# Second attention of a four-layer kernel: score products on 32 rows each, shifts written by the maximum itself, one ring of three PSUM banks

**Trace summary.** One profiled execution on the slowest core, in us unless ns is written; L12 is line 12 of the kernel. 1 busy time (PEld: TensorE's weight loads), 2 busy tenths in 40 slices (PEclk: granted clock), 3 DMA queues, 4 the chain that ended last, 5 costly groups with the idle time before them and its releaser, 6 DMA issues.

```text
span 328.2 us, 4320 instructions; the slowest of 8 cores (320.4 to 328.2 us)
## 1 busy us (share of the span) xinstructions
PE 279.5 (85%) x1487; PEld 188.2 (57%) x1491; DVE 246.4 (75%) x467; ACT 186.0 (57%) x359; POOL 135.9 (41%) x112
## 2 busy tenths in 40 slices
PE   6867365768999999994199999999899999899993
PEld 2546255456767776672167777744545444368773
DVE  6995967888888852589997776769888882465885
ACT  2271254446878852394065787158666677529860
POOL 5599999970020000749980052199600000042101
PEclk9796876979999999998559999999999999999999
DMA  7511344456600078000000000000000000000000
GB/s 159 178 32 32 78 103 105 102 153 153 190 2 1 3 186 261 3 2 0 0 0 0 0 2 0 1 2 0 0 1 2 0 2 0 0 3 0 1 2 32
DMA packets 10906, 14.69 MB, mean 45 GB/s; under 512 B 3162, under 2 KB 4596, under 8 KB 10884
## 3 DMA queue, kind: packets, MB, share of 16 engines
q1 hardware_dynamic: 10852, 14.35, 16.7%
q0 software_dynamic: 32, 0.07, 0.2%
HBM read 9.43 MB, written 0.26 MB: 30 GB/s over the span
## 4 chain that ended last, share of the span: by engine, by line
PE 64%; DVE 26%; ACT 5%; POOL 2%; issue 1%; DMA 1%; POOLq 0%; DVEq 0%
DVE pb L1349 8%; PE ps L664 7%; PE ps L570 7%; PE ps L571 6%; PE ps L572 6%; PE ps L927 5%; PE ps L673 5%; PE ps L938 5%; PE ps L901 3%; PE ps L648 3%; PE ps L649 3%; ACT kst L1180 2%; DVE lo L1333 2%; PE ps L683 2%; DVE st L1242 2%; DVE hidl L1429 2%
## 5 line engine op out<-in xcount | busy, mean ns | idle before, releaser
L406 POOL TENSOR_TENSOR rstd<-mv,neghalf 128x2 f32<-128x2 f32 x16 | 11.4, 712 | 123.9 <-DVE mv L1251 123.2
L1083 ACT ACTIVATE pb<-ps,nm 128x128 f32<-128x128 f32 (+1 forms) x64 | 33.5, 530 | 38.6 <-DVE nm L1340 38.5
L1429 DVE TENSOR_TENSOR hidl<-hid,hidh 128x1024 fp32r<-128x1024 f32 x26 | 37.2, 1442 | 19.3 <-ACT hidh L1149 19.1
L1554 DVE TENSOR_REDUCE nm<-ps 128x2 f32<-128x1024 f32 x32 | 38.0, 1219 | 7.3 <-PE ps L901 6.6
L1204 ACT ACTIVATE pt<-ps 128x512 f32<-128x512 f32 x64 | 34.3, 597 | 15.3 <-PE ps L927 15.1
L1340 DVE TENSOR_REDUCE nm<-ps 128x1 f32<-128x128 f32 (+1 forms) x64 | 29.5, 484 | 16.6 <-PE ps L649 16.4
L1349 DVE TENSOR_SCALAR pb<-pb,rsum 128x128 f32<-128x128 f32 (+1 forms) x64 | 39.0, 670 | 0.6
L664 PE MATMUL ps<-ident,pb 128*128 128x128 f32 x160 | 23.8, 303 | 17.6 <-DVE pb L1349 17.6
L664 PEld LDWEIGHTS ps<-ident,pb 128*128 128x128 f32 x160 | 19.7, 155 | 22.2 <-DVE pb L1349 21.3
L1145 ACT ACTIVATE hid<-ps,f0b 128x512 f32<-128x512 f32 x36 | 23.4, 680 | 11.5 <-PE ps L572 11.5
L1149 ACT ACTIVATE hidh<-hid 128x1024 fp32r<-128x1024 f32 x26 | 27.6, 1061 | 0.8
(11 more groups left out here) (269 smaller groups left out, 697.5 us busy)
## 6 DMA issues: line engine op xcount, KB each, us to landing
f0w<-f0w SPq DMA_DIRECT2D x12, 256.0 KB, 5.5
f1w<-f1w SPq DMA_DIRECT2D x8, 256.0 KB, 8.2
qs<-hi SPq DMA_DIRECT2D x24, 64.0 KB, 2.0
qs<-lo SPq DMA_DIRECT2D x24, 64.0 KB, 2.0
f0w_late<-f0w SPq DMA_DIRECT2D x6, 256.0 KB, 5.1
ks<-hi SPq DMA_DIRECT2D x12, 64.0 KB, 2.0
ks<-lo SPq DMA_DIRECT2D x12, 64.0 KB, 2.0
wo<-wo SPq DMA_DIRECT2D x1, 512.0 KB, 7.7
```

The costliest lines, as they stand in the source:

```text
L1083: act.activation(pb[:, h % 2, SEG[i]:SEG[i] + n], ps[:, i, 0:n], ACT.Exp, bias=nm[:, u % 8:u % 8 + 1], accum_out=sums[:, h % 2, i:i + 1]). ...
L1429: dve.tensor_tensor(hidl[:, e % 2, two, :], hid[:, e % 2, two, :], hidh[:, e % 2, two, :].bitcast(F32), ALU.subtract).then_inc(f_lo[k], 1)
L1554: dve.tensor_reduce(nm1[:, i, n, 2 * pair:2 * pair + 2], ps[:, 2 * (m % 2):2 * (m % 2) + 2, :], AX_X, ALU.max, negate=True).then_inc(c_nm, 1)
```

**Timings so far.**

| what | value |
| --- | --- |
| median of three executions | 328.14 us (327.2 to 329.67) |
| span of the profiled execution, slowest core | 328.2 us |
| spans of the 8 cores | 320.4 to 328.2 us |
| busy, whole span: PE, DVE, ACT, POOL | 279.5, 246.4, 186.0, 135.9 us |
| 32 reductions to maxima (DVE L1554) | 38.0 us, 1219 ns each |
| 64 exponentials (ACT L1204) | 34.3 us, 597 ns each |
| 64 score products for the maxima (PE L901) | 19.8 us, 417 ns each |
| 64 score products for the exponentials (PE L927) | 22.1 us, 431 ns each |

**Task.**

```python
def _L1_attn_ref(x, w_Q, w_K, w_V):
    # 16 heads of 8 channels, no mask; T = 512, E = 128
    q = (x @ w_Q).reshape(Bs, Ts, H, HD).transpose(0, 2, 1, 3)
    ...
    scores = jnp.einsum('bhtd,bhsd->bhts', q, k) / jnp.sqrt(jnp.asarray(HD, x.dtype))
    probs = jax.nn.softmax(scores, axis=-1)
    attn = jnp.einsum('bhts,bhsd->bhtd', probs, v)
    return attn.transpose(0, 2, 1, 3).reshape(Bs, Ts, H * HD)
```

**Change tried.** Queries and keys of four heads stay stacked in one tile (`kst` shrinks from 16 tiles to 4, and its memset goes), and each head's score products read only its own 32 rows, two heads on two different row groups one after the other. A step of the maxima now is one pair of heads and one block of queries, a pair's four blocks in a row. The reduction writes its result straight, rounded, to the place from which TensorE turns it (`nmw`, now 192 columns for each block and group, whose memset waits until the layer's input is normalised). TensorE adds the queries to it in PSUM, and ACT copies the half of a pair of heads out, so that shifted queries are made for each pair instead of for four heads. The stacked operands, the shifted queries and the second product's tiles share one ring of three banks (4, 5, 6) that ACT alone empties. The sums are copied out by ACT, except for the last group. The maxima run six steps ahead of the exponentials. In the diff, "..." also stands for removed lines that the listing above shows.

```diff
-STEPS = NB * 4 // 2
-TILES = NB * 4
-QUADS = TILES // 4
-MAXIMA = [min(STEPS + 3 + 2 * (q + 1), NQ * STEPS) for q in range(NQ * QUADS)]
-LAST = (NQ - 1) * TILES
-PRING = 8
+PAIRS = 2 * NQ
+CSTEPS = NB * PAIRS
+AHEAD = 6
+RING = 3
+PRING = 16
...
-        kst = at(f0w_at, "kst", [P, H1, T], F32R)
+        kst = sb("kst", [P, NQ, T], F32R)
         vs = sb("vs", [P, NB, H1, D1 + 1])
-        pt1 = sb("pt1", [P, PRING, T])
+        pt1 = at(f0w_at, "pt1", [P, PRING, T])
         zt = sb("zt", [P, NQ, T])
         att = sb("att", [P, NB, C])
-        nmw = sb("nmw", [P, NB, P], F32R)
+        nmw = sb("nmw", [P, NQ, NB, 3 * 64], F32R)
...
+        def stack_slot(u):
+            return u
+        def shift_slot(u):
+            return STACKS + (2 * (NB * u - 1) + u if u else 0)
+        def exp_slot(e, j):
+            return STACKS + 2 * e + j + min(PAIRS, 1 + (e + 1) // NB)
+        def ring_bank(slot):
+            return 4 + slot % RING
...
-            pool.wait_ge(f_y["b"], DIRECT)
-            pool.memset(kst[:].bitcast(F32), 0.0).then_inc(const, 1)
             power("bo")
             power("ci")
+            pool.wait_ge(xn_ready, 6)
+            pool.memset(nmw[:].bitcast(F32), 0.0).then_inc(const, 1)
             pool.memset(vs[:, :, :, D1:D1 + 1], 1.0).then_inc(const, 1)
-            pool.memset(nmw[:].bitcast(F32), 0.0).then_inc(const, 1)
...
             def c_max_scores(m):
...
+                n, pair, i = m // (2 * NB), m // NB % 2, m % NB
+                if m == 0:
+                    pe.wait_ge(c_copied, 2)
+                elif m % (2 * NB) == 0:
+                    pe.wait_ge(c_drained, stack_slot(2 * n - 1) + 1)
                 if m >= 2:
                     pe.wait_ge(c_nm, m - 1)
                 for s in range(2):
-                    last = pe.matmul(ps[:, 2 * (m % 2) + s, :], qst[:, n, i * P:i * P + P],
-                                     kst[:, 4 * n + 2 * pair + s, :], start=True, stop=True)
+                    rows = slice(32 * (2 * pair + s), 32 * (2 * pair + s) + 32)
+                    last = pe.matmul(ps[:, 2 * (m % 2) + s, :], qst[rows, n, i * P:i * P + P], kst[rows, n, :],
+                                     start=True, stop=True)
                 last.then_inc(c_s1, 1)
-            def c_with_maxima(n):
-                if n == 0:
-                    pe.wait_ge(c_copied, q_copied(NQ - 1))
-                else:
-                    pe.wait_ge(c_qm, n)
-                pe.wait_ge(c_nmw, n + 1)
+            def c_shifted_queries(u):
+                n, columns, slot = u // 2, slice(64 * (u % 2), 64 * (u % 2) + P), shift_slot(u)
+                pe.wait_ge(c_drained, slot - RING + 1)
+                pe.wait_ge(c_nm, NB * (u + 1))
+                bank = ring_bank(slot)
+                pe.matmul(ps[:, bank, :], identr[:], qst[:, n, :], start=True, stop=False)
                 for t in range(NB):
...
+                    last = pe.matmul(ps[:, bank, t * P:t * P + P], nmw[:, n, t, columns], identr[:], start=False,
+                                     stop=(t == NB - 1))
+                last.then_inc(c_filled, 1)
+            def c_exp_scores(e):
+                n, pair, kb = e // (2 * NB), e // NB % 2, e % NB
+                if kb == 0:
+                    pe.wait_ge(c_drained, shift_slot(e // NB) + 1)
+                for j in range(2):
+                    g = 2 * pair + j
+                    rows = slice(32 * g, 32 * g + 32)
+                    slot = exp_slot(e, j)
+                    pe.wait_ge(c_drained, slot - RING + 1)
+                    pe.matmul(ps[:, ring_bank(slot), :], kst[rows, n, kb * P:kb * P + P], qmt[rows, n, :],
+                              start=True, stop=True).then_inc(c_filled, 1)
+            def c_weighted_values(n, kb):
+                if n == 0 and kb == 0:
+                    pe.wait_ge(c_v, 1)
+                elif kb == 0:
+                    pe.wait_ge(c_z, n)
+                pe.wait_ge(c_drained, exp_slot(2 * NB * n + NB + kb, 1) + 1)
+                for g in range(4):
+                    tile = 2 * (2 * NB * n + NB * (g // 2) + kb) + g % 2
+                    last = pe.matmul(ps[32 * g:32 * g + D1 + 1, 7, :], vs[:, kb, 4 * n + g, :],
+                                     pt1[:, tile % PRING, :], start=(kb == 0), stop=(kb == NB - 1),
+                                     skip_group_check=True)
+                last.then_inc(c_pv, 1)
...
+            c_later_stack(0)
+            c_later_stack(1)
+            c_max_scores(0)
+            c_max_scores(1)
             keep_warm(7, 2)
...
+            c_later_stack(2)
+            c_max_scores(2)
+            c_later_stack(3)
+            keep_warm(7, 2)
+            for t in range(NB):
+                last = pe.matmul(ps[:, 7, t * P:t * P + P], xt[:, t * P:t * P + P], w1v[:], start=True, stop=True)
+            last.then_inc(c_v_ps, 1)
+            c_max_scores(3)
+            c_later_stack(4)
+            c_max_scores(4)
+            c_later_stack(5)
+            c_max_scores(5)
+            c_shifted_queries(0)
+            for e in range(CSTEPS):
+                c_exp_scores(e)
+                if e + AHEAD < CSTEPS:
+                    c_max_scores(e + AHEAD)
+                if e % NB == NB - 2 and e // NB + 1 < PAIRS:
+                    c_shifted_queries(e // NB + 1)
+                n, v = e // (2 * NB), e % (2 * NB)
+                if v == 5:
+                    c_weighted_values(n, 0)
+                if v == 6 and n == NQ - 1:
+                    c_weighted_values(n, 1)
+                if v == 7:
+                    c_weighted_values(n, 2 if n == NQ - 1 else 1)
+                if n >= 1 and v == 0:
+                    c_weighted_values(n - 1, 2)
+                if n >= 1 and v == 2:
+                    c_weighted_values(n - 1, 3)
+                if n == NQ - 1 and v in (3, 4):
+                    c_back(v - 3)
             c_back(NQ - 2)
-            for g in range(4):
-                c_weighted_values(NQ * TILES - 4 + g)
+            c_weighted_values(NQ - 1, 3)
...
-            for m in range(NQ * TILES):
-                act.wait_ge(c_s2, m + 1)
-                if m >= PRING:
-                    act.wait_ge(c_pv, m - PRING + 1)
-                act.activation(pt1[:, m % PRING, :], ps[:, exp_bank(m), :], ACT.Exp, scale=SC1).then_inc(c_exp, 1)
+            def c_stack(n, keys, bank):
+                if keys:
+                    return act.activation(kst[:, n, :], ps[:, bank, :], ACT.Identity, bias=ones_at[:])
+                return act.activation(qst[:, n, :], ps[:, bank, :], ACT.Copy)
+            def c_later_stack(u):
+                slot = stack_slot(u)
+                act.wait_ge(c_filled, slot + 1)
+                c_stack(1 + u // 2, 1 - u % 2, ring_bank(slot)).then_inc(c_drained, 1)
+            def c_shifted_queries(u):
+                n, rows, slot = u // 2, slice(64 * (u % 2), 64 * (u % 2) + 64), shift_slot(u)
+                act.wait_ge(c_filled, slot + 1)
+                act.activation(qmt[rows, n, :], ps[rows, ring_bank(slot), :], ACT.Copy).then_inc(c_drained, 1)
+            def c_exponentials(e):
+                n, kb = e // (2 * NB), e % NB
+                if e >= 2 * NB:
+                    act.wait_ge(c_pv, NB * (n - 1) + kb + 1)
+                for j in range(2):
+                    slot = exp_slot(e, j)
+                    act.wait_ge(c_filled, slot + 1)
+                    act.activation(pt1[:, (2 * e + j) % PRING, :], ps[:, ring_bank(slot), :], ACT.Exp,
+                                   scale=SC1).then_inc(c_drained, 1)
+            def c_sums(n):
+                act.wait_ge(c_pv, NB * (n + 1))
+                act.activation(zt[:, n, :], ps[:, 7, :], ACT.Copy).then_inc(c_z, 1)
+            for keys, bank in ((1, 6), (0, 1)):
+                act.wait_ge(c_stack_ps, 2 - keys)
+                c_stack(0, keys, bank).then_inc(c_copied, 1)
+            for u in range(4):
+                c_later_stack(u)
+            act.wait_ge(c_v_ps, 1)
+            act.activation(vs[:, :, :, 0:D1].rearrange("p t h d -> p (t h) d"),
+                           ps[:, 7, :].rearrange("p (t d) -> p t d", d=D1), ACT.Copy).then_inc(c_v, 1)
+            for u in range(4, STACKS):
+                c_later_stack(u)
+            c_shifted_queries(0)
+            for e in range(CSTEPS):
+                if e % NB == NB - 1 and e // NB + 1 < PAIRS:
+                    c_shifted_queries(e // NB + 1)
+                c_exponentials(e)
+                if e >= 2 * NB and e % (2 * NB) == 3:
+                    c_sums(e // (2 * NB) - 1)
...
             def c_maxima(m):
-                n, v = m // STEPS, m % STEPS
-                i, pair = v // 2, v % 2
+                n, pair, i = m // (2 * NB), m // NB % 2, m % NB
+                shifts = nmw[:].rearrange("p n t (g r) -> p n t g r", r=32)
                 dve.wait_ge(c_s1, m + 1)
...
```

(90 more changed lines are left out.)

**Outcome.** Change in run time: +2.8%.

The changed kernel takes 339.4 us (median of 4, 336.2 to 350.1), the kernel before 328.4 us in the same comparison; the ratio is 1.0278, with an interval of 1.0231 to 1.0325. Ratios leave out executions in a slower state of the chip, in which some cores show a lower clock whatever the kernel (here the one of 350.1 us), so 1.0278 isn't 339.4 divided by 328.4. The profiled execution of the changed kernel took 336.2 us, with a span of 334.4 us on its slowest core and 326.4 to 334.4 us on the eight.

A forecast was written before the change was run, and what follows sets the result against it. ACT was to bound the second attention: exponentials from about 228.6 us plus four groups of 11.4 us end at 274.2 us instead of 282.7 us, 8.5 us off the path, so 319.5 us, range 314 to 326.

The forecast's parts named there:

- The first shifted queries, and with them the first exponentials, come 6 to 7 us earlier: Start of second attention: shifted queries wait for four maxima, not eight, coming about 7 us after the first reduction, not 13.6.
- the sum: Second attention: exponentials from about 228.6 us plus four groups of 11.4 us end at 274.2 us, against 282.7 us before.
- Pairs of score products overlap on two row groups: In the 45 us of second-attention rounds, each pair of score products can overlap, as value products already do on column groups.
- Four heads take 11.4 us each time: Second-attention rounds: ACT's exponentials and copies take about 10.2 us per four heads, plus 1 to 1.5 us for ring waits.
- The strongest way to the other side: Second attention: narrower products halve TensorE's clock, groups take some 16 us, kernel about 338 us; slower by over 1%: chance 0.08.
- Stages before and after stay: Outside the second attention: stages before and after, with the tail, unchanged, so 8.5 us off the path gives 319.5 us.

**Why the prediction was wrong.**

The forecast was 319.5 us, 8.5 us faster than the 328 us of before; the kernel came out 2.8% slower (ratio 1.0278, median 339.4 us). Main cause: score products that read 32 rows instead of 128 take TensorE's granted clock down. In the attention stage the changed kernel had a mean clock of 0.73 to 0.81 where the kernel before had 1.00, and the stage took 72.4 to 77.0 us where it had taken 66.8 us. With the old order and only the rows cut, seven cores of eight in the profiled execution fell to 0.58 or 0.59 and the kernel took 351.6 us (ratio 1.0666); with the new order and the rows put back to 128 all eight stood at 1.00.

Point by point:

- *The first shifted queries, and with them the first exponentials, come 6 to 7 us earlier.* Right by the distance from the first reduction: 7.9 us on the slowest core (221.1 to 229.0 us), against 14.2 us before (221.6 to 235.8 us), 6.3 us less. But the first reduction itself came 5.2 us into the stage instead of 4.5 us, so the stage gained 5.6 us by it; and the sum took 7.2 us (from 235.8 to 228.6 us).
- *Pairs of score products overlap on two row groups.* Right as a mechanism: at 246.07 and 246.08 us all four of a step start together. What the forecast left out is what this does to the clock.
- *Four heads take 11.4 us each time, because ACT is the busiest (10.2 us) and the ring adds 1 to 1.5 us.* This is the step of the sum that failed, twice. At full clock the changed kernel needed 12.8 us from one group to the next: ACT waited 2.7 us for exponential tiles in that group, nearly all of it behind the four groups of value products, each of which holds TensorE for 0.98 us, while a ring of three banks holds at most three exponentials of 0.52 us each. The term was mis-sized by about 1.4 us a group, four times. With every score product on 128 rows and at full clock, cutting the value products to a quarter of their columns took 9.4 us off the stage. Whether the length of one piece or the sum of TensorE's time is what costs there isn't settled. Then the half clock came on top: the exponential phase, 46.8 us before and 51.3 us in the new order at full clock, took 58 to 63 us.
- *The strongest way to the other side is a clock that drops to half, at 338 us.* That is what happened: the ratio of 1.0278 puts the kernel at 337.6 us. The price came out in part by luck, since the forecast had the half clock all through and groups of 16 us, while the clock was at half for only a part of the stage (a mean of 0.73 to 0.81) and the phase of 58 to 63 us makes 14.5 to 16 us a group. The error was its weight of 0.08. The rows told against counting on the clock: before, TensorE had its full clock with 59.7 of 61 us busy and 15 dummy products in the stage; the change kept 8 of these and took work out of TensorE, on a stage where by the forecast itself ACT was to set the pace. The forecast's reason, too little work for TensorE, isn't shown either: with products of 128 rows it kept the clock through a stretch with 3.37 of 4.5 us busy, and with products of 32 rows and a dummy in every step it lost it behind 4.05 of 4.5 us.
- *Stages before and after stay.* Right: behind the last sums all kernels take 44.2 to 44.5 us.

Would the forecast have held at full clock? No. With dummy products only in the gaps where TensorE waited, four cores of the profiled execution kept 1.00 and their stage took 66.5 us, about the 66.8 us of before. The timed ratio was 0.9996 (0.9922 to 1.007), but for the two shortest of twelve executions alone; the others took 332.3 to 351.3 us. On the four cores at full clock the exponentials began 13.8 us into the stage instead of 18.8 us, which gained 5.0 us, and their phase took 51.3 us instead of 46.8 us, which gave 4.5 us back. The forecast had 7.2 us for the first and a phase of 45.6 us. The clock cost 6 to 10 us beyond that. The Trainium skill, "TensorEngine Tiling (Array Packing)", PSUM Bottleneck, says that tiling speeds up TensorE and not the reading of PSUM; the trace agrees, as an exponential, which reads PSUM, took 597 ns before and 605 ns with products that ran four at once.

Open: what in the engine's work decides the fall. The busy share of the profile doesn't tell it: 95% busy stood at half clock for 70 us, and 3.37 of 4.5 us busy kept the full one. Open too is whether shorter pieces of value products or a larger ring would make the new order faster than the old one; neither was run.

**What to carry to other kernels.**

Before you pack small products on row groups, ask who sets the pace of the stage. If it is the engines that empty PSUM, TensorE's saved time gains nothing, and the granted clock may halve and slow the products that weren't packed too (here those with the values, from 0.98 to 1.83 us a group). Read the clock by stretch and by core before you read anything else, and if you add filler products, put them into gaps that TensorE has anyway (here they gave the full clock to four cores of eight in the best of twelve executions, and fillers in every step made things worse). In a ring, compare the longest thing that TensorE does in one piece with what the ring holds for the engine that empties it.

**What was not expected of the hardware.**

- The same program can settle at either clock. With the rows alone cut, one core got its full clock back (stage 70.4 us) and seven didn't (87.9 to 89.3 us), in one execution. In the four executions of that kernel none, one, two and three of the eight cores had a span under 331 us, and the others 342.7 us or more.
- More dummy products can mean a lower clock. With none in the loop the stage's clock was 0.73 to 0.81; with one in every step, between products of 32 rows, it was 0.64 to 0.72, and the stage went to 92.8 to 101.1 us, six more dummies at its start included.
- Products of 32 rows don't load their weights beside a 128-row product that runs ahead of them: behind two dummies the loads stood without work for 0.42 us at full clock and 0.83 us at half.
